# The running sum of squares moves from GpSimd to VectorE

## The edit

GpSimd's addition of the squares is taken out of its program, and one with the same operands is put in VectorE's step, behind the row statistics of tile j+3 and ahead of the running sum of tile j-2. It takes tile j-3, as GpSimd did, and waits for ScalarE's square of that tile. VectorE's loop runs one step longer at its end, GpSimd's three steps shorter.

```diff
--- before.py
+++ after.py
@@ -487,20 +487,8 @@
                     pool.wait_ge(x_loaded[slot], 16 * use + 16)
                     gather(ring[0:rows, slot, :], sum0, node_row, n, rows, x_patched[slot],
                            bounds_check=ET * P - 1, oob_is_err=False)
-                if exists(i, j - 3):
-                    n, slot, use, rows = tile(i, j - 3)
-                    add_squares(n, (j - 3) % 2, rows)
-
-            def add_squares(n, par, rows):
-                pool.wait_ge(S["sq_ready"], n + 1)
-                if not isinstance(n, int) or n > 0:
-                    pool.wait_ge(S["acc2_ready"], n)
-                pool.tensor_tensor(acc[0:rows, 1, :], acc[0:rows, 1, :], sq[0:rows, par, :],
-                                   ALU.add).then_inc(S["acc2_ready"], 1)
-
-            pool.wait_ge(S["acc_zeroed"], 2)
-
-            for n in range(-4, NT + 3):
+
+            for n in range(-4, NT):
                 node_rows(0, n)
 
 
@@ -1021,6 +1009,13 @@
                     dve.wait_ge(x_patched[slot], 16 * use + 16)
                     row_stats(slot, rows, ring[0:rows, slot, :])
                     dve.wait_ge(S["stats6"], n + 1)
+                if exists(i, j - 3):
+                    n, slot, use, rows = tile(i, j - 3)
+                    dve.wait_ge(S["sq_ready"], n + 1)
+                    if steady(i, n, 1):
+                        dve.wait_ge(S["acc2_ready"], n)
+                    dve.tensor_tensor(acc[0:rows, 1, :], acc[0:rows, 1, :], sq[0:rows, (j - 3) % 2, :],
+                                      ALU.add).then_inc(S["acc2_ready"], 1)
                 if exists(i, j - 2):
                     n, slot, use, rows = tile(i, j - 2)
                     dve.wait_ge(S["h_ready"], n + 1)
@@ -1037,7 +1032,7 @@
 
             dve.wait_ge(S["negb_ready"], 1)
             dve.wait_ge(S["acc_zeroed"], 2)
-            node_steps(dve, node_vec, 3, 2)
+            node_steps(dve, node_vec, 3, 3)
 
 
             dve.wait_ge(rows_loaded[0], 16 * (ET // 4 + 1))
```

## The computation

```python
# x: (10000, 512) f32; src, dst: (5000,), dst sorted; edge_attr: (5000, 512); W: (512, 512)
x = layernorm(x + L0(x, edge_attr, coeffs, src, dst, paths))   # 64 products per edge, summed by dst
x = layernorm(x + L1(x, src, dst, W, b, gamma, beta))

def L1(x, src, dst, W, b, gamma, beta):
    agg = segment_sum(x[src], dst)
    indeg = segment_sum(ones, dst)
    h = where(indeg[:, None] > 0, agg, x)
    h = relu(h @ W.T + b)
    mean, var = h.mean(axis=0), h.var(axis=0)                  # over all 10000 rows
    return (h - mean) * rsqrt(var + 1e-5) * gamma + beta
```

## Baseline

| | |
|---|---|
| time, median of three | 944.5 us |
| the profiled execution, its own time | 949.13 us |
| its span in the profile | 947.1 us |
| mean granted TensorE clock over the span | 0.888 |
| VectorE busy, whole span | 747.1 us (79%) |
| TensorE matmul busy, whole span | 646.6 us (68%) |
| GpSimd busy, whole span | 487.1 us (51%) |
| 450 to 500 us: TensorE / VectorE / ScalarE / GpSimd busy, clock | 42.73 / 45.85 / 33.15 / 29.10 us, 1.00 |
| 500 to 550 us: the same | 42.11 / 43.64 / 28.80 / 27.03 us, 0.87 |
| 550 to 600 us: the same | 43.80 / 43.65 / 32.34 / 27.99 us, 0.92 |

### One profiled run, no edit

The page is one execution under the profiler, slowest core; times in us unless marked ns, Lnnn a source line. Parts: engine busy times, 40 slices in busy tenths (PEclk is TensorE's granted clock), DMA queues, the critical chain, the costliest instruction groups (busy, mean ns, idle before and its releaser), DMA issues. The chain is left out here.

```text
span 947.1 us, 14935 instructions
## 1 busy us (share of the span) xinstructions
PE 646.6 (68%) x2292; PEld 408.9 (43%) x2292; DVE 747.1 (79%) x1763; ACT 431.4 (46%) x976; POOL 487.1 (51%) x463
## 2 busy tenths in 40 slices
PE   0003206406163498888888888987699999999997
PEld 0003204305142376666666776765366533333332
DVE  3678999999977278898998898897587556776775
ACT  3002303413433456666666565665588434444444
POOL 4754847576651244555555455555655443444440
PEclk9999557858777799999999898999799899999999
DMA  6634507618255466666666666663799658888885
GB/s 243 208 96 131 159 13 239 194 29 240 67 143 182 151 216 199 205 225 209 227 218 202 210 212 208 201 213 119 236 289 284 213 172 264 264 274 270 274 280 191
DMA packets 96176, 188.69 MB, mean 199 GB/s; under 512 B 18026, under 2 KB 18232, under 8 KB 95742
## 3 DMA queue, kind: packets, MB, share of 16 engines
q1 hardware_dynamic: 69470, 130.01, 40.0%
q0 software_dynamic: 26656, 58.21, 22.0%
HBM read 129.16 MB, written 83.78 MB: 225 GB/s over the span
## 5 line engine op out<-in xcount | busy, mean ns | idle before, releaser
L951 DVE SCALAR_TENSOR_TENSOR arena<-arena 128x320 f32 (+1 forms) x320 | 154.1, 482 | 35.7 <-issue 12.9
L421 POOL DMA_INDIRECT ring<-sum,node_row x79 | 85.3, 1080 | 150.1 <-DMA ring<-in_x 124.5
L959 DVE TENSOR_TENSOR arena<-arena 128x320 f32 (+1 forms) x320 | 133.7, 418 | 3.5 <-DVE arena L959 1.8
L421 POOL DMA_INDIRECT arena<-sum,node_row x79 | 78.8, 997 | 109.5 <-DVE arena L1099 91.3
L784 ACT ACTIVATE stdv<-mv,epsc 128x1 f32<-128x1 f32 (+1 forms) x158 | 46.4, 294 | 194.2 <-DVE mv L988 194.2
L600 PE MATMUL p_z<-W_hi,x_hi 128*128 128x512 f32 (+1 forms) x316 | 131.4, 416 | 0.0
L601 PE MATMUL p_z<-W_lo,x_hi 128*128 128x512 f32 (+1 forms) x316 | 130.4, 413 | 0.0
L597 PE MATMUL p_z<-W_hi,x_lo 128*128 128x512 f32 (+1 forms) x316 | 98.5, 436 | 46.6 <-DVE x_lo L1007 46.2
L498 POOL TENSOR_TENSOR acc<-acc,sq 128x512 f32<-128x512 f32 (+1 forms) x79 | 102.4, 1297 | 17.2 <-ACT sq L788 15.2
L1035 DVE SCALAR_TENSOR_TENSOR acc<-arena,noedge,acc 128x512 f32<-128x512 f32 (+1 forms) x79 | 102.2, 1293 | 11.5 <-DVE stat L984 3.3
L559 PE MATMUL p_z<-ring,ident 128*128 128x256 f32 x80 | 25.2, 444 | 107.1 <-DMA ring<-in_x,cols_i 105.2
(11 more groups left out here) (171 smaller groups left out, 1411.1 us busy)
## 6 DMA issues: line engine op xcount, KB each, us to landing
ring<-in_x SPq DMA_DIRECT2D x78, 256.0 KB, 2.8
x_d<-ring SPq DMA_DIRECT2D x78, 256.0 KB, 2.9
z_d<-arena SPq DMA_DIRECT2D x78, 256.0 KB, 2.1
ring<-x_d SPq DMA_DIRECT2D x78, 256.0 KB, 3.2
sum<-ring SPq DMA_DIRECT2D x60, 256.0 KB, 4.0
out<-xT SPq DMA_DIRECT2D x26, 256.0 KB, 2.7
out<-WT SPq DMA_DIRECT2D x26, 256.0 KB, 2.6
out<-acc SPq DMA_DIRECT2D x26, 256.0 KB, 2.7
```

The costliest lines, as they stand in the source:

```text
L421: pool.indirect_dma_start(dest, None, table, bass.IndirectOffsetOnAxis(index[0:rows, at:at + 1], 0), **bounds).then_inc(done, 16)
L951: dve.scalar_tensor_tensor(prod[n % 4].rearrange("p (t s) -> p t s", s=EXT)[:, 0:size, :], part(x_src[k], src, size), coef[:, n:n + 1], pa ...
L959: dve.tensor_tensor(to, to, prod[n % 4].rearrange("p (t s) -> p t s", s=EXT)[:, 0:size, :], ALU.add).then_inc(S["path_step"], 1)
```

## Timing with the edit

The edit saved 3.0% of the run time.

The kernel takes 916.7 us after the change (912.98 to 922.58, four runs) and 944.7 us before (944.1 to 948.89, four runs): a ratio of 0.970 with a 95% interval of 0.964 to 0.976, 28 us less. The forecast was 938 us, 927 to 948: the direction held, the size was four times too small (28 against 7 us).

What follows compares the result with a forecast made beforehand. VectorE was taken to bound the node stage: 0.78 us a step back, less 688 ns for the new addition, net 0.09 us, over 79 steps 7 us: 944.5 - 7 = 937.5 us. Forecast 938 us, range 927 to 948.

Steps and rivals of the forecast that it cites:

- The main cause: Node stage, VectorE: scalar_tensor_tensor seems to stand still while GpSimd adds; without that addition 0.78 us a step comes back.
- The step that failed: Node stage, VectorE: the new tensor_tensor was charged 688 ns a step, as L1018 takes, leaving net 0.09 us.
- the overlap of neighbouring records: VectorE in the node stage: neighbouring operations overlap by some 0.08 us, so the gain can be twice the 7 us.
- this pause: VectorE, ahead of the running sum: the new operation fills it, given with the overlap as reason for up to twice the gain.
- The low clock: Node stage, stretches at a low TensorE clock: TensorE sets the step there and nothing is gained; no size given.
- The rival, waits for the squares: Node stage: VectorE waits in order for ScalarE's squares; 20 steps lose 1 us each, 957 us; slower by over 0.5%: 0.17.

## Afterwards

### Why the prediction had the right cause and a quarter of the size

**The main cause, which was forecast, holds.** VectorE's operations with two inputs in SBUF stood still while GpSimd added, 0.78 us a step: the running sum took 1285 ns and takes 744 now, the one-column operation 405 and now 160. The removal alone, with the sum of squares left out, took 4.9% off the time (46 us of 945). A spare addition put back on GpSimd in the changed kernel, on tiles that nobody needs, made it 4% slower; its operations grew by 0.54 us a step and its steps by 0.52, while VectorE's wait for gathered rows did not grow (0.11 us a step, against 0.12). So it is the addition running on GpSimd that costs, and not who needs its result, nor the gathers that follow it on GpSimd. The trace of before says the same case by case: from 345 to 640 us 48 running sums overlap an addition of GpSimd by over 0.1 us; all end 0.54 to 0.57 us behind it, and the rest take 0.75 us.

The Trainium skill, page "SBUF — State Buffer", section "Who interferes with whom", says that a VectorE instruction with two SBUF inputs contends with a GpSimd instruction that reads SBUF, and that such contention is an exclusive lock. This case agrees: the 48 running sums ended 0.54 to 0.57 us after GpSimd's addition, while the statistics, with one input, kept their 0.69 us.

**The step that failed: the addition was charged at its full duration.** The sum was 0.78 us back less 0.69 us for the new operation, 0.09 us a step, 7 us. With and without it on VectorE the step is 3.759 and 3.577 us: it costs 0.18 us. Removing gave 0.59 us instead of 0.78, though it also brought TensorE's clock to 1.00. Both terms were durations, and a duration isn't a share of the step where the engine also waits. Without the addition VectorE waits 0.38 us a step for gathered rows, with it 0.12. Even in a step without any such wait the addition moves the running sum behind it by 0.49 us and not by 0.69. The net is 0.59 - 0.18 = 0.41 us a step, 32 us in the traces, 28 us in the times.

**Seen from the other side, the 0.41 us has three parts.** About 0.16 is durations (0.09) and the overlap of neighbouring records (0.08); the prediction named both. About 0.13 is the place: ahead of the running sum stood a pause of 0.165 us a step, and the addition fills it. With the addition behind the running sum the pause is back and the mean step is 3.889 us instead of 3.759 (by the times 7 us, with intervals that overlap). The prediction mentioned this pause but gave it no time of its own. About 0.12 is TensorE's clock and the waits for ScalarE that go with it: that much the step of the kernel before fell (4.165 to 4.045 us) when one more matmul a step kept the clock at 1.00. The parts are taken from separate runs; that they add up to 0.41 is a check and no proof that they are independent.

**The low clock was named on the wrong side.** The prediction held that in stretches of low clock nothing would be gained. They were in part made by the stalls: TensorE paused 2 us for a late low part of x and then often ran at the half clock for some microseconds. After the change the clock is 1.00. Stalls don't always bring it down, though: with the spare addition put back on GpSimd TensorE paused up to 2.3 us, and the mean clock stayed at 0.98. And the clock isn't the main cause: with one more matmul a step in the kernel before, which kept the clock at 1.00, the time fell by 0.65% (0.4 to 0.9%), 6 us, and with two by 0.3%, since the matmuls' own time probably eats part of the gain (two a step in the changed kernel made its step 0.10 us longer). The Trainium skill, "TensorE: Matmul & The Clock Gate", section "HAM oscillation — how this bites in real kernels", describes a kernel in which TensorE is throttled anew at each wait between bursts. The trace of before shows the like behind some of its pauses (granted clock 0.87 from 500 to 540 us), and here it was worth 6 us by the times and 9 by the steps, about 1%.

**The rival, waits for the squares, did not come.** 20 steps were to lose 1 us each. Idle time ahead of the new addition is 2.3 us in 48 steps, and in the whole node stage only three of its waits, 2.9 us in all, ended with a square. The forecast of such waits was read from a step at low clock, of which the changed kernel has none in that stretch.

### What to carry to other kernels

Where two engines may block each other, compare the same operation in a stage where the neighbour runs and in one where it doesn't, and count the difference against the bound engine. An operation added to an engine that still waits in some steps costs less than its duration (0.18 us a step for one of 0.69 us here), the more so when it fills a fixed pause between two dependent operations: take the idle time ahead of its neighbours off it. Stalls of the bound engine can also make TensorE pause and its clock fall; price that apart, by filling TensorE's pauses alone.

### What the runs showed of the hardware

- A one-column operation is held up like a wide one: 1.47 us instead of 0.16 at 435.35 us of before, with GpSimd's addition running from 435.49 to 436.79. The `max` right behind it, which also has two SBUF inputs, stayed at 0.68 us, as the wait had been taken ahead of it (it starts 0.04 us before GpSimd's addition ends):

```profile
435.35 1.47 DVE L997 SCALAR_TENSOR_TENSOR nmr<-mv,rstd 128x1 f32<-128x1 f32 x1
435.49 1.30 POOL L498 TENSOR_TENSOR acc<-acc,sq 128x512 f32<-128x512 f32 x1
...
436.75 0.68 DVE L1018 TENSOR_TENSOR arena<-arena,negb 128x512 f32 x1
```

- The end of the stall is the same to a few hundredths of a microsecond: a blocked one-column operation ends 0.02 to 0.04 us behind GpSimd's addition (20 cases from 345 to 640 us of before), a blocked running sum 0.54 to 0.57 us behind it (48 cases).
- To begin first did not help VectorE there: in 8 of the 20 and 15 of the 48 its record begins ahead of GpSimd's, by up to 0.72 us, and yet ends behind it. At the end of the stage it was once the other way: the running sum at 654.73 us kept its 0.75 us, and GpSimd's addition, 0.48 us behind it, took 1.43 us instead of the usual 1.29. Records on GpSimd are rough; which of the two really asked first stays open.

```profile
450.82 2.39 DVE L1035 SCALAR_TENSOR_TENSOR acc<-arena,noedge,acc 128x512 f32<-128x512 f32 x1
451.38 1.28 POOL L498 TENSOR_TENSOR acc<-acc,sq 128x512 f32<-128x512 f32 x1
...
654.73 0.75 DVE L1035 SCALAR_TENSOR_TENSOR acc<-arena,noedge,acc 128x512 f32<-128x512 f32 x1
655.21 1.43 POOL L498 TENSOR_TENSOR acc<-acc,sq 128x512 f32<-128x512 f32 x1 [2.26 <-ACT sq L788]
```

- GpSimd's gathers, 79 of about 1.06 us, held up nothing: the running sum of the changed kernel takes 736 to 752 ns in all 79 steps.
- Neighbouring VectorE records overlap by 0.08 us where no wait stands between them: in the clean step above, the operation of 0.69 us at 410.76 is followed by the next at 411.37, 0.61 us later.
